# A four-layer kernel's front: step products on two row groups of TensorE, tap scaling behind the normalised inputs, the tail's first loads one piece per step

## What was changed

The 8 step rows are produced twice by the X product, on rows 32 to 39 and 64 to 71 (the columns of Wx are repeated, with zeros between), and block b's step product reads its own copy. Both step products of a chunk are issued one after the other in one iteration, and the iteration that held the second holds none. The scaling of the taps waits for the four normalised input chunks. The tail's first inputs are loaded in steps 6, 7 and 10 to 14 in place of step 4, each piece after that step's `place_max`.

```diff
+DT_AT = 32, 64
...
-                sp.dma_start(S.w_dt[BC:BC + DR, d, :], dr["w_dt"][d]).then_inc(next_in, 16)
+                for b in range(NB):
+                    sp.dma_start(S.w_dt[DT_AT[b]:DT_AT[b] + DR, d, P * b:P * (b + 1)], dr["w_dt"][d][:, P * b:P * (b + 1)])\
+                        .then_inc(next_in, 16)
...
-        bcx = sb("mp_bcx", [BC + DR, 2, CH])
+        bcx = sb("mp_bcx", [DT_AT[1] + DR, 2, CH])
...
                     for st in (u_st, z_st, bc_st, dt_st, dtu_st):
                         for done in st:
                             sp.wait_ge(done, 16 * NN // len(st))
-                    for i in range(2):
-                        first.load_steps(S, sp, i, first_in[i], 0)
-                        first.load_steps(S, sp, i, first_in[2 + i], 1)
-                        first.load_uz(S, sp, i, first_in[4 + i])
-                    for m in range(Inputs.NBC):
-                        first.load_bc(S, sp, m, first_in[6 + m])
+                if s in (6, 7):
+                    first.load_steps(S, sp, s - 6, first_in[s - 6], 0)
+                    first.load_steps(S, sp, s - 6, first_in[s - 4], 1)
+                if 10 <= s < 10 + Inputs.NBC:
+                    first.load_bc(S, sp, s - 10, first_in[s - 4])
+                if s in (12, 13):
+                    first.load_uz(S, sp, s - 12, first_in[s - 8])
...
             pool.memset(ones[:, :], 1.0).then_inc(ones_ready, 1)
+            pool.wait_ge(hn_ready, NCH)
             scaled_taps(0)
             scaled_taps(1)
...
-                    act.activation(bcx[:, n % 2, :], bank[0:BC + DR, :], ACT.Copy).then_inc(prep_free, 1)
+                    act.activation(bcx[:, n % 2, :], bank[0:DT_AT[1] + DR, :], ACT.Copy).then_inc(prep_free, 1)
...
-                        mm = pe.matmul(out[0:BC + DR, :], S.w_x[:, d, b, :], u[:, n % NUS, b, :], start=(b == 0), stop=(b == NB - 1))
+                        mm = pe.matmul(out[0:DT_AT[1] + DR, :], S.w_x[:, d, b, :], u[:, n % NUS, b, :], start=(b == 0), stop=(b == NB - 1))
...
-                    mm = pe.matmul(out, S.w_dt[BC:BC + DR, d, P * b:P * (b + 1)], bcx[BC:BC + DR, n % 2, :], start=True, stop=True)
+                    rows = slice(DT_AT[b], DT_AT[b] + DR)
+                    mm = pe.matmul(out, S.w_dt[rows, d, P * b:P * (b + 1)], bcx[rows, n % 2, :], start=True, stop=True)
...
             for n in range(JOBS + LEAD):
-                if n < len(beside):
+                if n < len(beside) and not (beside[n][0] == "D" and beside[n][2]):
                     step(beside[n])
+                    if beside[n][0] == "D":
+                        step(beside[n + 1])
                 if n == JOBS:
                     turn_max(0)
                 maxima(n)
```

More of the change, by code:

```diff
@@ L134, in _ @@
                 sp.dma_start(S.w_x[:, d, :, :], dr["w_x"][d].rearrange("(b p) e -> p b e", p=P)).then_inc(next_in, 16)
-                sp.dma_start(S.w_dt[BC:BC + DR, d, :], dr["w_dt"][d]).then_inc(next_in, 16)
+                for b in range(NB):
+                    sp.dma_start(S.w_dt[DT_AT[b]:DT_AT[b] + DR, d, P * b:P * (b + 1)], dr["w_dt"][d][:, P * b:P * (b + 1)])\
+                        .then_inc(next_in, 16)
             sp.wait_ge(w_in, 16)
-            sp.wait_ge(next_in, 16 * (5 + 2 * (KC + 3)))
+            sp.wait_ge(next_in, 16 * (5 + 2 * (KC + 4)))
         @block.gpsimd
@@ L1737, in build @@
             S.w_in, S.taps = sb(early, "mp_w_in", [P, 2, 2 * DI]), sb(early, "mp_taps", [P, 2, KC, DI])
-            S.w_x, S.w_dt = sb(early, "mp_w_x", [P, 2, NB, BC + DR]), sb(early, "mp_w_dt", [P, 2, DI])
+            S.w_x, S.w_dt = sb(early, "mp_w_x", [P, 2, NB, DT_AT[1] + DR]), sb(early, "mp_w_dt", [P, 2, DI])
             S.xh = sb(early, "xh", [P, 2, T])
@@ L1775, in pack @@
         wx = a[f"L1_attn_{d}_Wx"].T
-        w_x.append(np.concatenate([wx[:, DR:], wx[:, :DR]], axis=1))
+        dt_cols = wx[:, :DR]
+        w_x.append(np.concatenate([wx[:, DR:], dt_cols, np.zeros((DI, DT_AT[1] - DT_AT[0] - DR), wx.dtype), dt_cols], axis=1))
         taps.append(a[f"L1_attn_{d}_convw"][:, 0, :].T)
```

## The computation

```python
def _mamba(x, Win, convw, convb, Wx, Wdt, bdt, Alog, Dp, Wout):
    u, z = jnp.split(jnp.einsum('bld,ed->ble', x, Win), 2, axis=-1)
    uc = conv(u, convw) + convb                       # 4 taps, per channel, 256 channels
    u = jax.nn.silu(uc)
    xdbl = jnp.einsum('bld,ed->ble', u, Wx)           # 256 -> 8 + 16 + 16
    dtr, Bm, Cm = jnp.split(xdbl, [DT_RANK, DT_RANK + D_STATE], axis=-1)
    dt = jax.nn.softplus(jnp.einsum('blr,dr->bld', dtr, Wdt) + bdt)   # 8 -> 256: the step product
    # h = exp(dt*A)*h + dt*u*B;  y = sum(h*C);  y = (y + u*D) * silu(z) @ Wout
```

## Where the time went without the edit

| what | value |
|---|---|
| median of 3 runs | 1444.27 us |
| the profiled execution, its own time | 1445.8 us |
| its span | 1444.0 us |
| busy: PE / VectorE / ScalarE / GpSimd | 69% / 86% / 60% / 36% |
| row maxima (L817) | 1024 of 684 ns, 638.3 us |
| exponentials (L793) | 512 of 1021 ns, 495.2 us |
| scores (L992), idle before them | 20.9 us, of it 11.7 us until the maxima had landed (at_mrow) |
| step products (L949) | 32 records, 20.9 us |

### Its profile

The page is one execution under the profiler, slowest core; times in us unless marked ns, Lnnn a source line. Parts: engine busy times, 40 slices in busy tenths (PEclk is TensorE's granted clock), DMA queues, the critical chain, the costliest instruction groups (busy, mean ns, idle before and its releaser), DMA issues. The chain is left out here.

```text
span 1444.0 us, 18181 instructions
## 1 busy us (share of the span) xinstructions
PE 990.2 (69%) x5857; PEld 322.6 (22%) x5857; DVE 1239.1 (86%) x1858; ACT 863.3 (60%) x1282; POOL 515.5 (36%) x472
## 2 busy tenths in 40 slices
PE   1429998688888688888888888715425877753334
PEld 0124332111111111111111111202101554520111
DVE  7975366899999699999999995299999998978897
ACT  3124555777777477777777778735335665644332
POOL 1211022300000000000000000269799997979985
PEclk7769997799999899999999999955555787755555
DMA  3004233310009200000000000116558878685540
GB/s 91 0 3 152 107 130 144 111 39 1 1 11 192 70 1 1 16 15 23 2 1 1 1 1 2 42 24 135 106 138 182 207 188 198 176 198 127 129 105 12
DMA packets 88832, 111.40 MB, mean 77 GB/s; under 512 B 15587, under 2 KB 46090, under 8 KB 88738
## 3 DMA queue, kind: packets, MB, share of 16 engines
q1 hardware_dynamic: 87714, 108.16, 29.5%
q0 software_dynamic: 1024, 2.10, 0.5%
HBM read 84.36 MB, written 25.56 MB: 76 GB/s over the span
## 5 line engine op out<-in xcount | busy, mean ns | idle before, releaser
L817 DVE TENSOR_REDUCE at_mpart<-psum 128x1 f32<-128x512 f32 x1024 | 638.3, 684 | 64.1 <-PE psum L964 61.1
L793 ACT ACTIVATE at_probs<-psum 128x1024 f32<-128x1024 f32 x512 | 495.2, 1021 | 158.6 <-PE psum L992 158.3
L1313 POOL TENSOR_TENSOR t_inject<-shared 128x512 f32<-128x512 f32 x256 | 325.4, 1298 | 30.5 <-DMA shared<-mp_dtu_d 18.1
L1005 PE MATMUL psum<-at_probs,at_vg 128*32 128x512 f32 x2048 | 275.1, 610 | 0.5 <-ACT at_probs L793 0.4
L964 PE MATMUL psum<-at_ks,at_qs 56*128 56x512 bf16 x1024 | 203.4, 394 | 93.6 <-DVE at_mpart L817 92.9
L1672 PE MATMUL psum<-t_hc,stack 128*32 128x512 f32 x512 | 112.5, 964 | 186.8 <-DVE t_hc L1487 174.4
L689 POOL CAST at_m<-at_mneg 128x16 bf16<-128x16 f32 x16 | 3.1, 196 | 596.4 <-DVE at_mneg L822 586.1
L1365 ACT ACTIVATE psum<-shared,aneg 128x512 f32<-128x512 f32 x256 | 176.1, 694 | 52.7 <-DVE t_hc L1487 32.2
L1561 DVE TENSOR_TENSOR_SCAN psum<-psum,t_last,t_inject 128x512 f32<-128x512 f32 x142 | 180.4, 1284 | 15.5 <-issue 11.0
L992 PE MATMUL psum<-at_qs,at_ks 59*128 59x512 bf16 x1024 | 158.5, 381 | 20.9 <-DMA at_qs<-at_mrow 11.7
L964 PEld LDWEIGHTS psum<-at_ks,at_qs 56*128 56x128 bf16 x1024 | 49.4, 93 | 424.6 <-DVE at_mpart L817 408.7
(11 more groups left out here) (237 smaller groups left out, 933.5 us busy)
## 6 DMA issues: line engine op xcount, KB each, us to landing
shared<-mp_dt_d SPq DMA_DIRECT2D x64, 256.0 KB, 5.9
shared<-mp_dtu_d SPq DMA_DIRECT2D x64, 256.0 KB, 10.6
shared<-mp_bc_d SPq DMA_DIRECT2D x256, 64.0 KB, 5.5
t_w<-in_w SPq DMA_DIRECT2D x46, 256.0 KB
mp_u_d<-shared SPq DMA_DIRECT2D x8, 512.0 KB, 4.2
mp_z_d<-shared SPq DMA_DIRECT2D x8, 512.0 KB, 4.6
mp_dt_d<-shared SPq DMA_DIRECT2D x8, 512.0 KB, 2.9
mp_dtu_d<-shared SPq DMA_DIRECT2D x8, 512.0 KB, 2.7
```

Source lines behind the costliest of these rows:

```text
L793: act.activation(probs[:, u_ % 2, p, :], s_pair[p], ACT.Exp, scale=float(HD) ** -0.5).then_inc(probs_ready, 1)
L817: dve.reduce_max(mpart[:, s % 2, 2 * jp + b, i, kc:kc + 1], ring[x % 3], AX.X).then_inc(ring_free, 1)
L1005: mm = pe.matmul(o_bank[VW * j:VW * (j + 1), :], vg[:, g % 2, kt, j, :], probs[:, u_ % 2, j // 2, CH * (j % 2):CH * (j % 2 + 1)], start=(k ...
L1313: pool.tensor_tensor(inject[:, k % NI, :], dus[:, i % 2, j, :], bs[:, m % NBC, :], ALU.mult).then_inc(injected, 1)
```

## Expected

The prediction took TensorE, from 106 to about 250 us, and VectorE with its maxima, in the attention steps, as the bounds. It summed 1444.3 - 13 - 4 - 3 = 1424 us, range 1418 to 1432.

## Timing with the edit

Run time went down by 1.5%.

| | before | after |
|---|---|---|
| median, in the runs on record | 1444.05 us (4 runs) | 1420.88 us (4 runs) |
| ratio, 95% interval | | 0.9847 [0.9831, 0.9862] |
| the profiled execution's span | 1444.0 us | 1419.7 us |
| row maxima, idle before them until their scores | 61.1 us | 41.1 us |
| scores, idle before them in all | 20.9 us | 7.4 us |

The account below looks back on a forecast made before the run.

Parts of the forecast that it names:

- The loads: Attention steps, 440 to 500 us: spread out, the tail's first loads no longer delay a step's maxima; 13 us less.
- The taps: Front's start: with tap scaling behind the four normalised inputs, TensorE's first product starts about 4 us sooner; 4 us kept.
- The pairs of step products: Front before the first exponential: pairing gains little, but the last product moves forward, starting ScalarE's chain about 3 us sooner.
- The strongest way to the other side: Attention steps: each smaller load delays the maxima placed next, 22 us more, 1466 us; chance of slower 0.03.
- The last part: From the last maxima product to the end, which the change doesn't touch; the forecast's sum has no term for it.

## Review

### Why the forecast of the direction and size held, and which of its steps missed

The measured outcome is 23.2 us less in the first comparison, and 26.4 us in a second one on another chip. It has three causes that act one after the other. The largest is that the tail's first loads no longer hold up the maxima of a step: from the first exponential to the last product of the maxima the changed kernel takes 11.9 us less. The other two are the pairs of step products on two row groups and the tap scaling put behind the normalised inputs: they made the front up to the first exponential 14.0 us shorter.

Each part was also put alone into the kernel before. From the front's start to the last maxima product the loads gave 12.1 us, the pairs 7.9 and the taps 6.0, in one profile each. The sum, 26.0 us, is what the whole change gave between the same points (25.9 and 26.0 in its two profiles), but that it fits so well is partly luck. With the pairs alone the scores happened to wait 14.0 us behind the loads in place of 11.2, which hides a part of what the pairs gave; up to the first exponential they gave 9.6 us and the taps 5.7, 1.3 more than the two together in the changed kernel. By device times the single parts gave 12.7, 10.4 and 5.5 us, 28.6 in sum, each known within 2 to 4 us. The forecast was 1424 us, 20 us less, and the time was 1420.9.

- **The loads, forecast 13 us.** The reading was that the maxima of a step wait behind the tail's loads in the sync engine's program order, and that smaller pieces behind a step's maxima would be over long before the next. Right in mechanism, and 0.9 us too large: with the spread loads alone the kernel ran at 0.9909 of the time before (1433.51 us against 1446.25), and VectorE was busy 39.5 of the 40 us from 440 to 480, where it had been busy 30.8. That lateness is the cause, and not the traffic itself, was shown by moving the piece whole from step 4, where it starts 11.5 us behind the maxima, to step 6, where it starts 3.4 us behind them: the wait of the scores fell from 11.22 to 4.65 us and the time by 6.6 us. The forecast's step of some 45 us is about 41 us in the traces, which changes nothing of this.
- **The taps, forecast 4 us.** Right in mechanism, and mis-sized: with the taps alone put behind, the front up to the first exponential was 5.7 us shorter, and the kernel took 1440.75 us against 1446.25. 4.6 us of it are the earlier first product: before, the first of the four normalised inputs took 6.63 us, until GpSimd's memset and multiplications were over (6.4 us together, not the 8.00 of all four inputs, as the forecast read it), and it took 2.03 us with the taps behind. Another 1.0 us came right behind it: the sixteen records of the first products take 8.83 us in place of 9.88, at a mean granted clock of 0.81 in place of 0.72, since more of them run after it is back at its full level.
- **The pairs of step products, forecast 3 us; this step missed.** It said that pairs gain little, because one product with its pair of score products already takes 1.37 us, VectorE's time for two maxima, and that only the last product, moved forward, would pay. The second half came near, but only with the row groups. The 16 step products come in four groups of four. From the last group's first product to the first exponential it took 17.5 us before and 14.1 with the pairs on two row groups, 3.4 us less; with the pairs on the same rows it took 16.4. The first half failed, for it put at about nothing what lies ahead of that group, and 6.2 of the 9.6 us lie there: 2.0 us from the first group to the second, 0.8 to the third and 3.5 to the fourth, with 0.1 lost ahead of the first. The balance of 1.37 us is a figure of the full clock, and there the gain is indeed small (2.56 us for two iterations in place of 2.74). But the fourth product of every group ran wholly or in part at the lower level and took 1.53, 1.83, 2.07 and 2.07 us alone, against 1.37 us of maxima. On two row groups both products of a pair take 1.13 us in place of twice 1.12, and the step products' busy time falls from 20.9 to 9.4 us; the kernel took 1435.85 us against 1446.25. The row groups are what it hangs on: with the same order on the same rows a pair takes 1.98 us at full clock, the first two groups lose 3.4 us, as much as the last two gain, and the kernel took 1447.30 us. How much of the 6.2 us is the clock and how much the product that is out of the way, no run separates.
- **The strongest way to the other side, 1466 us,** would have had each smaller load hold up the maxima placed next. It did not happen: the scores and their weight loads waited 2.1 us for maxima in the whole changed kernel, against 24.7 before, and VectorE was busy 98 of every 100 us from 500 to 800 us, where the loads now lie.
- **The last part** was taken as untouched, and is: 564.5 and 561.3 us in two profiles of the same changed kernel, 561.5 to 563.9 us in the others.

With what the single profiles gave, the forecast's sum would have been 26 and not 20 us: 5 more for the pairs, 2 more for the taps, 1 less for the loads. The second comparison shows 26.4 us. The first shows 23.2: in the execution that was profiled the parts outside took 1.6 us more than before (1.1 less ahead of the front, 2.7 more behind the last maxima product). What made the rest of that difference wasn't followed up; it is of the size by which single executions of these kernels differ (the kernel before took between 1440.9 and 1452.6 us in its 32 executions on two chips).

The Trainium skill, page "TensorE: Matmul & The Clock Gate", section "Packing small matmuls — row/col tiling", says that products with a short contraction run beside each other when their operands start in different row groups, and gives 3.07 times for four of them; the trace agrees in kind, with 1.98 us for two products on the same rows and 1.13 us on two groups, 1.75 times.

### What to carry to other kernels

Before a pair of equal products is written off because another engine is as slow, look at how long each takes where the granted clock is at its lower level, and at which of them stands at the head of a chain of tables and activations: most of the gain was there, not in the iterations at full clock. And without row groups of their own the pairs gave nothing. The bulk load in the program-ordered queue cost here about what it made the next urgent transfer late, so the cheap cure was to issue it right behind an urgent transfer, in pieces that are over before the next one. Where two engines get in each other's way, put the work behind whatever feeds the engine that sets the time, even if the other one is then held up later.

### What the runs showed of the hardware

- One VectorE operation of 128 x 512 elements that otherwise takes 0.53 us lasted 6.63 us at the start of the front before, until GpSimd had finished a memset and both multiplications that followed it back to back. After the change the first one lasted 2.03 us, through the memset alone. Before the change VectorE did not get in between GpSimd's instructions. In the changed kernel it did: an operation issued during the first of the two multiplications lasted 2.57 us and ended 0.29 us behind that multiplication, when GpSimd had begun the second. The page "SBUF — State Buffer" of the Trainium skill, section "Who interferes with whom", names the port pair that VectorE and GpSimd share as the one place in SBUF where engines contend; these durations agree that the two do.
- A two-operand VectorE operation, 0.69 us by itself, lasted 2.83 us beside GpSimd's multiplication (104.81 to 107.64, GpSimd until 107.10), while the maxima, which VectorE reads from PSUM, kept about their 0.68 us beside such work (four in 2.67 us at 249.17, in the kernel before, while GpSimd multiplied from 248.20 to 253.76).
- Forty transfers of 64 KB took the sync engine 23.95 us to issue in one piece, 0.60 us each; eight of them alone took 3.66 us, 0.46 us each.
- After the first wait for maxima (11.22 us without a product) the granted clock was down to 0.82 in the next 20 us window; with the loads alone spread it was 1.00 in the same window. The loads alone gave 12.1 us up to the last maxima product, 0.9 more than the wait.
